# Tokenizer and attention in one program block, with W_in and the first rows of h prepared at the tokenizer's end

### What is the reference?

```python
# tokenizer: 256 x 16 = 4096 rows h of 512
h = gelu(einsum('nm,bpmd->bpnd', adj, xg) @ w1)
g = einsum('nm,bpnd->bpmd', adj, h) @ w2
h = g.reshape(b, p, f * s2) @ wp
# attention on layer-normed rows, 8 heads of 64, 32 slices
x_mid = (layernorm(h) @ W_in + b_in)      # split into heads
q = softmax(x_mid @ Wq, axis=-1)
k = softmax(x_mid @ Wk, axis=-2)
v = x_mid @ Wv
h = h + (q @ (k^T v)) @ W_out + b_out
# experts: gate softmax, top 2 rows of 16 each, two dense layers, weighted scatter-add
h = h + experts(layernorm(h))
```

### What does the change do?

The two stage functions now return one function for each engine, and a single program block calls the tokenizer's and then attention's on each engine. Semaphores of the tokenizer live as long as the program, and the attention stage waits on them where it reuses the tokenizer's buffers. W_in is loaded into the buffer `hn` during the last tokenizer block and is cast and subtracted in four parts between the tokenizer's last two steps. The statistics of 30 of the 32 row tiles are taken there as well, and the first 512 rows are normed; the last two tiles follow in the attention stage. The loads are issued in another order, W_out is cast after the first projections, and the last block's q, now kept in `hn`, is computed in five pieces over the steps of stage b of the last but one. Indentation is left out of this diff.

```diff
-        with nc.Block() as block:      # one block per stage
...
+        with nc.Block() as block:
+            @block.sync
+            def _(sp):
+                token.sync(sp)
+                attention.sync(sp)
...
             @block.scalar
+            def _(act):
+                token.scalar(act, early)
+                attention.scalar(act)
...
 # end of the tokenizer, GpSimd
-                for u in range(2):
-                    pool.wait_ge(h_stored[u], 16 * (BLOCKS // 2))
 # end of the tokenizer, ScalarE
                 g_high_part(end - 2, i - 2, duo)
+            early.cast_w_in(act)
                 g_high_part(end - 1, i - 1, duo)
+            early.root(act)
                 copy_h_at(i - 1, BLOCKS - ROUND)
 # end of the tokenizer, VectorE
                 g_low_part(end - 2, i - 2)
+            early.subtract_w_in(dve)
+            early.variances(dve)
                 g_low_part(end - 1, i - 1)
+            early.norm(dve)
                 copy_h_at(i - 1, BLOCKS - ROUND)
-                stats_at(i - 1, BLOCKS - ROUND)
+        def last_stats(dve):
+            for s in range(SUBS):
+                dve.wait_ge(h_copied[s], BLOCKS)
+                nc.vector.bn_stats(stats[:, NTILES - SUBS + s, :], h_out[:, 1, s]).then_inc(stats_taken, 1)
 # new helpers of the attention stage
+        NORM_TILES = ((0, NTILES - SUBS), (NTILES - SUBS, NTILES))
+        def variances_of(dve, part):
+            lo, hi = NORM_TILES[part]
+            dve.wait_ge(main.stats_taken, hi)
+            for t in range(lo, hi):
+                last = nc.vector.bn_aggr(mean_var[:, t, :], stats[:, t, :])
...
+        def cast_w_in(act):
+            act.wait_ge(w_in_loaded, 16)
+            act.wait_ge(main.y_low, STEPS * (BLOCKS - 1) + 9)
+            for k in range(KD):
+                nc.scalar.copy(w_in[:, PART_HIGH, k], hn[:, k]).then_inc(w_in_high, 1)
+        def subtract_w_in(dve):
+            for k in range(KD):
+                dve.wait_ge(w_in_high, k + 1)
+                nc.vector.tensor_tensor(w_in[:, PART_LOW, k], hn[:, k], high(w_in[:, PART_HIGH, k]), ALU.subtract
+                                        ).then_inc(w_in_low, 1)
+        def norm_first(dve):
+            inverse(dve, 0)
+            dve.wait_ge(w_in_low, KD)
+            layernorm(dve, 0)
 # loads of the attention stage
-                sp.dma_start(b_in_row[:], ...).then_inc(w_loaded, 16)
-                sp.dma_start(b_out_all[:], b_out.partition_broadcast(P)).then_inc(w_loaded, 16)
+            sp.dma_start(hn[:], W_in.rearrange("(k p) n -> p k n", p=P)).then_inc(w_in_loaded, 16)
+            sp.wait_ge(main.y_low, STEPS * BLOCKS)
+            for u in range(2):
+                sp.wait_ge(main.h_stored[u], 16 * (BLOCKS // 2 - 1))
                 load_h(0)
-                sp.dma_start(w_raw, W_in.rearrange("(k p) n -> p k n", p=P)).then_inc(w_in_loaded, 16)
+            sp.wait_ge(main.proj_done[SUBS - 1], STEPS * BLOCKS)
+            sp.dma_start(b_in_row[:], ...).then_inc(w_loaded, 16)
+            load_h(1)
                 sp.dma_start(w_out_raw, W_out.rearrange("(k p) n -> p k n", p=P)).then_inc(w_out_loaded, 16)
+            sp.dma_start(b_out_all[:], b_out.partition_broadcast(P)).then_inc(w_loaded, 16)
                 sp.wait_ge(pair_loaded, 96)
 # start of attention, TensorE
-                pe.wait_ge(w_loaded, 32)
-                nc.tensor.transpose(ps_out[:, 0:KD], b_in_row[:], ident[0:KD, 0:KD]).then_inc(bias_turned, 1)
+            pe.wait_ge(main.gelu_done, 2 * STEPS * BLOCKS)
                 for t in range(TILES):
                     turn_rows(0, t)
-                pe.wait_ge(bias_ready, 1)
+            pe.wait_ge(w_loaded, 32)
+            for s in range(SUBS):
+                pe.wait_ge(main.h_copied[s], BLOCKS)
+            nc.tensor.transpose(ps_out[:, 0:KD], b_in_row[:], ident[0:KD, 0:KD]).then_inc(bias_turned, 1)
                 stage_a(0)
 # start of attention, ScalarE
-                act.wait_ge(stats_done, 1)
-                nc.scalar.activation(rstd[:], rstd[:], ACT.Sqrt).then_inc(std_done, 1)
-                act.wait_ge(w_in_loaded, 16)
-                nc.scalar.copy(w_in[:, PART_HIGH], w_raw).then_inc(w_in_high, 1)
                 for t in range(TILES):
                     turned_high(0, t)
-                act.wait_ge(w_out_loaded, 16)
-                nc.scalar.copy(w_out[:, PART_HIGH], w_out_raw).then_inc(w_out_high, 1)
+            root(act, 1)
                 act.wait_ge(bias_ready, 1)
                 x_mid(0)
                 exp_k_copy_qv(0)
+            act.wait_ge(w_out_loaded, 16)
+            nc.scalar.copy(w_out[:, PART_HIGH], w_out_raw).then_inc(w_out_high, 1)
                 for t in range(TILES):
                     turned_high(1, t)
 # stage b, VectorE; ScalarE has exp_q(b + 1) at step 3 instead of step 5
+            LAST_Q = (top_of_q, centre_q, lambda b: None, sum_q, norm_q)
                         if 2 <= step <= TILES + 1:
                             split_oT(b, step - 2)
+                    if b + 2 == ABLOCKS and step >= 1 and step - 1 < len(LAST_Q):
+                        LAST_Q[step - 1](b + 1)
...
-                            if b + 2 == ABLOCKS and step == TILES:
-                                centre_q(b + 1)
-                            if b + 2 == ABLOCKS and step == TILES + 1:
-                                norm_q(b + 1)
```

More of the change, by code:

```diff
@@ L1 @@
+from collections import namedtuple
 from contextlib import ExitStack
@@ L184, in tokenizer_block @@
         h_stored = [sem(f"h_stored{s}") for s in range(2)]
+        stats_taken = sem("stats_taken")
         def part_of(k):
@@ new lines, in gpsimd, with store_y, store_fold, front_quad @@
+        def gpsimd(pool):
+            def store_y(t, u, j):
+                n0, nn = NODE_SPLIT[j]
+                pool.wait_ge(y_copied[j], 2 * t + 2)
+                pool.dma_start(y_dram[t, n0:n0 + nn], y_out[0:nn, u, j]).then_inc(y_stored[u][j], 16)
+            def store_fold(i, s):
+                for j, (n0, nn) in enumerate(NODE_SPLIT):
+                    pool.wait_ge(fold_copied, 2 * i + j + 1)
+                    pool.dma_start(wfold_rows[n0:n0 + nn, bass.ds(i, 1), :].squeeze(1), wfold_out[0:nn, s, j]
+                                   ).then_inc(fold_stored[s], 16)
+            make_identity(nc, pool, ident, ident_ready)
+            nc.gpsimd.memset(w1_wide[:], 0.0).then_inc(wide_cleared, 1)
+            nc.gpsimd.memset(w2pair[:], 0.0).then_inc(wide_cleared, 1)
+            pool.wait_ge(wide_cleared, 2)
+            for q in range(NQ):
+                for n in range(2):
+                    row = RT * q + PATCH * n
+                    pool.dma_start(w1_wide[row:row + PATCH, n * HID:(n + 1) * HID], w1).then_inc(small_loaded, 16)
+            for n in range(2):
+                pool.dma_start(w2pair[n * HID:(n + 1) * HID, n * PATCH:(n + 1) * PATCH],
+                               w2).then_inc(small_loaded, 16)
+            def front_quad(quad, with_fold, first=False):
+                for s in range(XS):
+                    t = XS * quad + s
+                    if not (first and s == 0):
+                        store_y(t - 1, 1 - s % 2, 1)
+                    store_y(t, s % 2, 0)
+                    if with_fold:
+                        store_fold(t, s % 2)
+            front_quad(0, True, first=True)
+            with pool.Fori(1, FOLD_QUADS) as quad:
+                front_quad(quad, True)
+            with pool.Fori(FOLD_QUADS, QUADS_X) as quad:
+                front_quad(quad, False)
+            store_y(XTILES - 1, 1, 1)
+            def store_h(b, u):
+                for s in range(SUBS):
+                    pool.wait_ge(h_copied[s], b + 1)
+                pool.dma_start(h_rows[b], h_out[:, u]).then_inc(h_stored[u], 16)
+            with pool.Fori(0, BLOCKS // 2) as pair:
+                for u in range(2):
+                    store_h(2 * pair + u, u)
@@ new lines, in tensor, with fill_group, fold, front_quad @@
+        def tensor(pe):
+            def fill_group(t, u, j, g, first=False):
+                n0, nn = NODE_SPLIT[j]
+                lo, hi = NODE_GROUPS[g]
+                if j == 0:
+                    pe.wait_ge(x_low, NG * t + g + 1)
+                    if first:
+                        if g < NG - 1:
+                            pe.wait_ge(adj_low, g + 1)
+                        else:
+                            pe.wait_ge(adj_whole, 1)
+                for c in range(lo, hi):
+                    products = PRODUCTS if c < LAST else ((PART_HIGH, PART_HIGH), (PART_LOW, PART_LOW))
+                    for n, (a, v) in enumerate(products):
+                        for q in range(NQ):
+                            rows = slice(RT * q, RT * q + RT)
+                            last = nc.tensor.matmul(ps_y[0:nn, j, q, :], adjT[rows, a, c, n0:n0 + nn],
+                                                    xs[rows, u, v, c, :], start=(c == 0 and n == 0),
```

(282 more changed lines are left out.)

1872 lines of the change are left out of this document (791 added, 1081 removed).

### What does the profiler show before the change?

The page is one execution under the profiler, slowest core; times in us unless marked ns, Lnnn a source line. Parts: engine busy times, 40 slices in busy tenths (PEclk is TensorE's granted clock), DMA queues, the critical chain, the costliest instruction groups (busy, mean ns, idle before and its releaser), DMA issues. The chain is left out here.

```text
span 2240.5 us, 40923 instructions
## 1 busy us (share of the span) xinstructions
PE 2100.4 (94%) x16432; PEld 1468.5 (66%) x16432; DVE 1144.6 (51%) x1680; ACT 1265.4 (56%) x1762; POOL 277.4 (12%) x279
## 2 busy tenths in 40 slices
PE   6999998999999999999999997699998869999998
PEld 4666776566666665666656664477776657888886
DVE  6666786633333333333333332566666655555553
ACT  4666777766666665666656663334333226666664
POOL 1111111000000000000000000210000013444442
PEclk9999999999999999999999999799999979999999
DMA  8999999221222221222212210321111126767764
GB/s 327 337 330 338 338 366 348 91 71 53 71 71 71 62 72 30 71 71 71 72 53 71 68 33 10 119 87 65 57 57 38 54 95 189 198 181 187 189 184 74
DMA packets 182633, 295.24 MB, mean 132 GB/s; under 512 B 9189, under 2 KB 116312, under 8 KB 171736
## 3 DMA queue, kind: packets, MB, share of 16 engines
q1 hardware_dynamic: 155352, 189.74, 26.3%
q0 software_dynamic: 27136, 103.41, 14.6%
HBM read 189.83 MB, written 103.28 MB: 131 GB/s over the span
## 5 line engine op out<-in xcount | busy, mean ns | idle before, releaser
L558 ACT ACTIVATE hidden<-ps_hid 128x1536 f32<-128x1536 f32 x208 | 302.1, 1453 | 354.5 <-PE ps_hid L406 313.9
L434 PE MATMUL ps_h<-wfold_b,g_sb 128*128 128x512 f32 x1536 | 368.4, 395 | 0.0
L434 PEld LDWEIGHTS ps_h<-wfold_b,g_sb 128*128 128x128 f32 x1536 | 283.6, 188 | 80.8 <-issue 23.6
L356 PE MATMUL ps_y<-xs,adjT 32*128 32x512 f32 (+1 forms) x5120 | 303.3, 392 | 8.8 <-DVE xs L672 8.8
L356 PEld LDWEIGHTS ps_y<-xs,adjT 32*128 32x128 f32 (+1 forms) x5120 | 232.5, 164 | 84.3 <-issue 18.8
L434 PE MATMUL ps_h<-wfold_a,g_sb 128*128 128x512 f32 x960 | 230.9, 395 | 0.0
L406 PE MATMUL ps_hid<-y_split,w1t 32*128 32x512 f32 x2184 | 203.1, 427 | 21.4 <-issue 5.6
L755 DVE COPY g_raw<-ps_g 128x512 f32<-128x512 f32 x104 | 71.9, 692 | 292.1 <-PE ps_g L418 287.4
L406 PEld LDWEIGHTS ps_hid<-y_split,w1t 32*128 32x128 f32 x2184 | 105.2, 185 | 161.1 <-DVE g_raw L755 74.8
L434 PEld LDWEIGHTS ps_h<-wfold_a,g_sb 128*128 128x128 f32 x960 | 177.2, 188 | 50.1 <-issue 14.6
L418 PE MATMUL ps_g<-hidden,w2pair 128*32 128x512 f32 x1664 | 206.3, 614 | 0.0
(11 more groups left out here) (166 smaller groups left out, 2784.0 us busy)
## 6 DMA issues: line engine op xcount, KB each, us to landing
x_in<-in_x SPq DMA_DIRECT2D x32, 1656.0 KB, 11.2
y_dram<-y_out POOLq DMA_DIRECT2D x32, 1024.0 KB, 6.8
w_in<-in_L_ffn_w SPq DMA_DIRECT2D x32, 1024.0 KB, 6.8
y_dram<-y_out POOLq DMA_DIRECT2D x32, 640.0 KB, 8.1
y_turned<-y_dram SPq DMA_DIRECT2D x32, 640.0 KB, 5.5
y_turned<-y_dram SPq DMA_DIRECT2D x64, 256.0 KB, 3.1
y_turned<-y_dram SPq DMA_DIRECT2D x32, 512.0 KB, 4.7
wp_in<-in_L_tok_wp SPq DMA_DIRECT2D x32, 256.0 KB, 3.7
```

The source lines that it names most:

```text
L356: last = nc.tensor.matmul(ps_y[0:nn, j, q, :], adjT[rows, a, c, n0:n0 + nn], xs[rows, u, v, c, :], start=(c == 0 and n == 0), stop=(c == L ...
L434: last = nc.tensor.matmul(ps_h[:, s, :], g_sb[:, i % SLOTS, a, cols], wfold_at(v, 2 * n + c), start=(n == 0 and c == 0 and m == 0), stop=( ...
L558: nc.scalar.activation(hidden[:, i % SLOTS, 0:NQ - 1, :], ps_hid[:, 0:NQ - 1, :], ACT.Gelu).then_inc(gelu_done, 1)
```

### How fast was the old version?

| | |
|---|---|
| median of 3 runs | 2241.38 us (2241.15 to 2242.71) |
| the profiled execution's own time | 2242.4 us |
| its span | 2240.5 us |
| TensorE matmul busy | 2100.4 us (94%) |
| VectorE busy | 1144.6 us (51%) |
| ScalarE busy | 1265.4 us (56%) |
| GpSimd busy | 277.4 us (12%) |
| mean granted TensorE clock | 0.974 |

### What was expected?

The prediction took a serial chain at the seam, where TensorE loses 36.5 us without matrix work, as the bound. Its terms summed as 2241.4 - 26 + 3.5 - 3.5 = about 2215.5 us, range 2207 to 2224 us.

### Did it help?

The edit saved 0.95% of the run time.

The changed kernel takes 2220.66 us (median of 4 runs, 2217.86 to 2222.60) against 2241.64 us before: a ratio of 0.9905, 95% interval 0.9888 to 0.9922, 21 us less. The profiled execution took 2218.88 us, its span is 2217.2 us.

The account below looks back on a forecast made before the run.

Parts of the forecast that it names:

- the early work would fit into the tokenizer's last steps: During the last two tokenizer products: W_in, statistics of 30 of 32 tiles and first layer norm fit gaps of ScalarE and VectorE.
- b_out_all's load, queued behind two megabytes, would hold the first product: At the seam: the bias transpose waits for b_out_all; W_in's product begins near 1396.5 instead of 1422.5 us, 26 us less.
- W_out's cast and subtraction would give back 3.5 us: Before the turning of h's second block: cast (1.90 us) and subtraction (2.28 us) make TensorE wait, 3.5 us given back.
- spreading q would save 3.5 us: Last block but one: removes the 3.17 us wait and slower product, delays earlier steps about 1 us; 3.5 us less.

### Why was the prediction right in the main and 5 us too low?

The kernel became faster because 12.0 us instead of 36.5 us lie between the tokenizer's last product and the first product with W_in. The main cause is the removed boundary between the two program blocks: with it put back alone, all the early work kept, the kernel took 2233.75 us, 13.1 us more, and the product with W_in began 12.8 us later. That is a little over half of the 23.9 us by which this product moved. The other 11.1 us come from W_in and h's first block being loaded early and the work on them done early, taken together. Of this the work alone counts 2.4 us with the boundary gone: moved behind the tokenizer's end it gave 2223.08 us. The early loads were not tried alone, so how the rest is shared stays open.

Step by step:

- **That the early work would fit into the tokenizer's last steps** was right. Cast, subtraction, statistics and norm end at about 1385.5 us, the last projection at 1386.67 us. That is 0.6 us later than before, but the last steps lay 0.6 us later already ahead of the early work. With these steps unchanged, the last projection began anywhere from 1380.08 to 1381.63 us in the traces of the changed kernel and of three variants of it, so 0.6 us says nothing.
- **That b_out_all's load, queued behind two megabytes, would hold the first product** was right. I had the product at 1396.5 us, 26 us earlier than before; it began at 1398.65 us, 23.9 us earlier. The term is 2.1 us too large: 0.6 us is the tokenizer's later end, and the product began 12.0 us behind that end, not 10.5 us. With `b_out_all` issued first the kernel took 2213.70 us, 7.0 us less. I took this wait as given, but the transpose does not read `b_out_all`: the two bias loads share a semaphore. With one for each, TensorE would not wait for `b_out_all`; no run tried it. "DMA: Bandwidth & Descriptors" of the Trainium skill says, in "Queues, rings and completion order", that each DMA engine consumes a ring's descriptors in order. The traces are in line with it: 10.4 us from issue to use behind the two large loads, 4.6 us ahead of them.
- **That W_out's cast and subtraction would give back 3.5 us** is the term that was furthest off for its size. TensorE's wait there grew from 1.05 to 4.51 us, 3.5 us as I had it. But I put the clock at nothing: the product behind this wait ran at a mean granted clock of 0.85 and took 13.28 instead of 11.48 us, 1.8 us more. With W_out prepared earlier the kernel took 2215.35 us, and that 5.3 us is what the step gave back. "TensorE: Matmul & The Clock Gate" of the Trainium skill puts it, in "Part 1", as a clock of 1.2 GHz that activity raises to 2.4 GHz. The traces agree: behind the 4.51 us wait the granted clock was 0.50 for the product's first 3.5 us and 1.00 from 5.5 us on, and where the wait was 1.06 us it was 1.00 throughout.
- **That spreading q would save 3.5 us** was nearly right: 4.3 us by the trace of the stage. With q in two bunches again the kernel took 2225.93 us, 5.3 us more by the medians and 3.5 us by the stage in the trace. Here the clock was counted, and the stretched product went from 4.58 to 3.04 us.

By the trace the sum is 23.9 less, 5.3 given back and 4.3 less again, about 23 us instead of the 26 us forecast, and the profiled execution was 23.5 us faster than the profiled one before. So the terms account for 3 of the 5 us. The other 2 lie between the trace and the median, which says 21 us: the four runs lie 4.7 us apart, and only the second fastest has a trace. What the slower ones lost stays open. With W_out prepared earlier the runs lay 2.3 us apart. With `b_out_all` first they lay 3.0 us apart although the wait for W_out remained, so W_out alone does not settle it.

### What carries over to other kernels?

A program block's boundary in the middle of a kernel is a wait that every engine shares; look at the idle time in front of the first instructions behind it, and at what could have been loaded in it. When a chain is taken off the path, ask what ends next: here the early work was worth 2.4 us behind a small load that stood last in its queue, and 9.3 us once that load went first. Ask also whether the engine that waits needs that load, or only shares a semaphore with it. Price a new wait of TensorE together with the product that follows it, as the clock can make it half as dear again.

### What did the runs show of the hardware?

With the boundary between the two program blocks put back alone, GpSimd was idle for 13.0 us and TensorE for 15.39 us. The store that GpSimd waited for had landed 3.2 us after its issue; for about 10 us more no engine was busy.

GpSimd's addition of b_out waits for W_out's subtraction in the changed kernel, and now falls on VectorE's work on q. Both rows are of the changed kernel's timeline, two additions and one subtraction:

```profile
1425.61 9.04 POOL L1177 TENSOR_TENSOR h<-h,b_out_all 128x2048 f32<-128x2048 f32 x2 [25.11 <-issue]
...
1430.42 5.32 DVE L1484 TENSOR_TENSOR q_prob<-qv,q_red 128x1024 f32<-128x1024 f32 x1
```

and the same subtraction in the kernel before, with no addition beside it:

```profile
1450.79 1.22 DVE L1406 TENSOR_TENSOR q_prob<-qv,q_red 128x1024 f32<-128x1024 f32 x1
```

The two additions took 4.5 us each. The subtraction began 0.3 us behind the start of the second, near 1430.1 us, and ended 1.1 us behind its end, which is about its own length. "SBUF — State Buffer" of the Trainium skill calls the port that the two engines share an exclusive lock, in "Who interferes with whom". The traces agree: the subtraction took 5.32 us here, 1.22 us in the kernel before, and 1.22 us again with W_out prepared earlier, where the additions had begun at 1405.98 us and were over. TensorE did not wait for it here: the turning of q stood at its place between the projections, with no idle time in front of it.
